# Three score buffers, one bank for the values and one shared bank for all side products

**Profiler page.** The page is one execution under the profiler, slowest core; times in us unless marked ns, Lnnn a source line. Parts: engine busy times, 40 slices in busy tenths (PEclk is TensorE's granted clock), DMA queues, the critical chain, the costliest instruction groups (busy, mean ns, idle before and its releaser), DMA issues. The chain is left out here.

```text
span 2159.4 us, 87147 instructions
## 1 busy us (share of the span) xinstructions
PE 1926.6 (89%) x34968; PEld 1104.9 (51%) x34968; DVE 1493.2 (69%) x1332; ACT 1543.5 (71%) x2243; POOL 1525.4 (71%) x818
## 2 busy tenths in 40 slices
PE   8499999999999999999999999989999999999666
PEld 4255555555555555555555555555555555555343
DVE  5467767676768677676767677767767676768654
ACT  6377777777777777777777777777877777777330
POOL 0077877777888878787778788877877787878210
PEclk9799999999999999999999999999999999999678
DMA  9701111111110111111111110111111111110365
GB/s 263 234 14 35 53 35 53 35 53 35 42 35 32 35 36 53 35 53 35 53 35 42 35 46 22 46 42 35 53 35 53 35 53 36 42 33 33 132 254 177
DMA packets 51121, 132.77 MB, mean 61 GB/s; under 512 B 10827, under 2 KB 11723, under 8 KB 49931
## 3 DMA queue, kind: packets, MB, share of 16 engines
q1 hardware_dynamic: 50459, 125.86, 19.0%
q10 hardware_dynamic: 240, 0.88, 0.1%
HBM read 77.89 MB, written 38.63 MB: 54 GB/s over the span
## 5 line engine op out<-in xcount | busy, mean ns | idle before, releaser
L619 POOL TENSOR_TENSOR sampled_acc_g<-sampled_acc_g,sampled_probs_g 128x768 f32<-128x768 f32 x672 | 1259.5, 1874 | 205.9 <-ACT sampled_probs_g L574 171.0
L768 DVE TENSOR_REDUCE sampled_acc_v<-sampled_probs_v 128x768 f32<-128x2304 f32 x288 | 809.0, 2809 | 274.3 <-PE sampled_y_ps L466 264.7
L445 PE MATMUL sampled_s_ps<-sampled_q,sampled_k 97*32 97x384 f16 x13840 | 900.0, 335 | 78.4 <-ACT sampled_probs_g L574 60.8
L574 ACT ACTIVATE sampled_probs_g<-sampled_s_ps 128x768 f32<-128x768 f32 x864 | 701.3, 812 | 210.7 <-PE sampled_s_ps L445 182.0
L574 ACT ACTIVATE sampled_probs_v<-sampled_s_ps 128x768 f32<-128x768 f32 x864 | 699.5, 810 | 175.9 <-PE sampled_s_ps L445 144.8
L445 PEld LDWEIGHTS sampled_s_ps<-sampled_q,sampled_k 97*32 97x32 f16 x13840 | 320.0, 97 | 403.4 <-ACT sampled_probs_g L574 199.3
L522 PE MATMUL sampled_y_ps<-sampled_probs_g,sampled_v 128*32 128x192 f32 x6912 | 452.2, 335 | 0.0
L522 PE MATMUL sampled_y_ps<-sampled_probs_v,sampled_v 128*32 128x192 f32 x6912 | 451.8, 336 | 0.0
L619 POOL TENSOR_TENSOR sampled_acc_g<-sampled_probs_g 128x768 f32<-128x768 f32 x96 | 175.3, 1826 | 192.4 <-ACT sampled_probs_g L574 192.4
L522 PEld LDWEIGHTS sampled_y_ps<-sampled_probs_g,sampled_v 128*32 128x32 f32 x6912 | 199.2, 112 | 123.6 <-issue 56.8
L522 PEld LDWEIGHTS sampled_y_ps<-sampled_probs_v,sampled_v 128*32 128x32 f32 x6912 | 199.0, 112 | 102.4 <-issue 29.8
(11 more groups left out here) (157 smaller groups left out, 1436.3 us busy)
## 6 DMA issues: line engine op xcount, KB each, us to landing
t_all<-sampled_t_now SPq DMA_DIRECT2D x17, 576.0 KB, 3.3
sampled_q<-qk_hi SPq DMA_DIRECT2D x66, 144.0 KB, 2.7
sampled_k<-qk_hi SPq DMA_DIRECT2D x66, 144.0 KB, 3.2
sampled_v<-v_scr SPq DMA_DIRECT2D x33, 288.0 KB, 3.8
x_in<-in_x SPq DMA_DIRECT2D x32, 288.0 KB, 4.5
sampled_feat<-in_x SPq DMA_DIRECT2D x32, 288.0 KB, 4.3
x_tok_scr<-sampled_x_tok SPq DMA_DIRECT2D x16, 576.0 KB, 4.9
out<-sampled_f_later SPq DMA_DIRECT2D x32, 288.0 KB, 4.3
```

The source lines that it names most:

```text
L445: last = nc.tensor.matmul(s_ps[t % 2][g * CI:(g + 1) * CI, b, 0:HALF], k[j][:, kt * P + g * CI:kt * P + (g + 1) * CI], q[j][:, cols], star ...
L574: nc.scalar.activation(probs_of(t).rearrange("p (b i) -> p b i", b=2), s_ps[t % 2][:, :, 0:HALF], ACT.Exp).then_inc(exp_done, 1)
L619: nc.gpsimd.tensor_tensor(acc[:, :], first, probs_of(t), ALU.add).then_inc(add_g, 2 if kt == 3 else 1)
L768: nc.vector.tensor_reduce(acc_v[done % BATCHES][:, :], probs_v[:, low:low + BATCH, :].rearrange("p r i -> p i r"), AX.X, ALU.add).then_inc ...
```

**Timings so far.**

| | before |
|---|---|
| time, median of 3 | 2165.64 us (2160.34 to 2168.0) |
| profiled execution: time, span | 2161.14 us, 2159.4 us |
| busy: TensorE, VectorE, ScalarE, GpSimd | 1926.6, 1493.2, 1543.5, 1525.4 us |
| exponentials (L574, two groups of 864) | 812 and 810 ns each |
| GpSimd additions (L619, x672) | 1874 ns each |
| VectorE sum of three tiles (L768, x288) | 2809 ns each |
| VectorE reciprocal (L731, x97) | 1350 ns each |
| ScalarE copy of a side bank (L547, 128x384, x96) | 491 ns each |

**Reference program.**

```python
q, k, v = proj(features, Wq, bq), proj(features, Wk, bk), proj(features, Wv, bv)
kb, vb = previous image's k, v;  ka, va = next image's k, v
def attend(kk, vv):
    f = jnp.einsum('nqd,nkd->nqk', q, kk)
    a = jax.nn.softmax(f, axis=-1)
    y = jnp.einsum('nqk,nkd->nqd', a, vv)
    z = jnp.einsum('nqd,cd->nqc', y, Wz) + bz
    return z.transpose(0, 2, 1).reshape(n, c, h, w)
x = attend(kb, vb) + attend(ka, va) + features
t = tokens(x)
t = t + linear_attention(layer_norm(t))
t = t + experts(layer_norm(t))
```

**Patch.** The score buffers become three (six banks), and TensorE makes scores three tiles ahead. The values keep one bank: after the first exponential of a block ScalarE copies the finished values of the former block to `y_raw`, and TensorE's first values product waits for that copy. One last bank serves every side unit, and denominators and output projection become side units (`den`, `z`) in it. A unit now waits until the one before it was read. The denominators are made ahead of the values product of their step instead of behind it, VectorE divides one step earlier, and ScalarE reads its units one step after they are made instead of two. Several places in the plan move by a few steps.

```diff
 RING = 12
+AHEAD = 3
 BATCH, BATCHES = 3, 3
 COLS = HW // 2
-DEN_AT, PROJECT_AT = 4, 11
 CHUNK = 384
...
-        recip, y_one = sb("recip", [P, QG]), sb("y_one", [P, QG])
+        y_raw, y_one = sb("y_raw", [P, QG]), sb("y_one", [P, QG])
         y_sum = sb("y_sum", [P, NSB, QG])
         chunks = 1 if sample else HW // CHUNK
         max_part = sb("max_part", [P, KT, chunks])
         shift = [sb(f"shift{j}", [P, KT], F16) for j in range(2)]
         rows = [sb(f"rows{j}", [KT, P], F16) for j in range(2)]
-        s_ps = [ps(f"s_ps{b}", [P, 2, 512]) for b in range(2)]
-        y_ps = [ps(f"y_ps{b}", [P, 512]) for b in range(2)]
-        u_ps = [ps(f"u_ps{b}", [P, 512]) for b in range(2)]
+        s_ps = [ps(f"s_ps{b}", [P, 2, 512]) for b in range(AHEAD)]
+        y_ps, u_ps = ps("y_ps", [P, 512]), ps("u_ps", [P, 512])
...
+        SHIFT_AT = ((7, 9, 19, 24, 26, 29), (70, 72, 74, 78, 80, 86))
         for j in range(2):
             for u, (kind, what) in enumerate(shift_units):
-                plan.append((j * PAIR_TILES + 9 + 32 * u // UNITS, kind, (1 - j, u, what), "v"))
-
-        IN_AT, SUM_AT, CENTRE_AT, SQUARE_AT = (15, 63), (20, 68), (22, 70), (27, 76)
-        VAR_AT, RSTD_AT, NORM_AT, BACK_AT = (34, 83), (39, 88), (42, 93), (46, 98)
+                at = SHIFT_AT[j][u] if sample else SHIFT_AT[j][0] + 28 * u // UNITS
+                plan.append((at, kind, (1 - j, u, what), "v"))
+
+        IN_AT, SUM_AT, CENTRE_AT, SQUARE_AT = (13, 64), (20, 70), (22, 71), (27, 76)
+        VAR_AT, RSTD_AT, NORM_AT = (34, 84), (38, 87), (41, 89)
+        BACK_AT = ((48, 50, 52), (92, 96, 98))
+        DEN_AT, PROJECT_AT = 4, 11
         for r in range(2):
             plan += [(IN_AT[r] + 2 * i, "in", (r, i), "a") for i in range(NT // 3)]
-            plan += [(BACK_AT[r] + 2 * i, "back", (r, i), "a") for i in range(NT // 3)]
-        plan += [(46, "gram", (), "v"), (49, "gram_v", (), "a"), (52, "mix", (), "v")]
-        plan += [(57 + 2 * c, "mixed", (c,), "v") for c in range(NCH)]
-        plan += [(104 + 2 * c, "logits", (c,), "v") for c in range(COLS // 2 // LCH)]
+            plan += [(BACK_AT[r][i], "back", (r, i), "a") for i in range(NT // 3)]
+        plan += [(44, "gram", (), "v"), (46, "gram_v", (), "a"), (54, "mix", (), "v")]
+        plan += [((56, 60, 62)[c], "mixed", (c,), "v") for c in range(NCH)]
+        plan += [(103 + 2 * c, "logits", (c,), "v") for c in range(COLS // 2 // LCH)]
+        plan += [(sbi * KT + DEN_AT, "den", (sbi,), "v") for sbi in range(SBS)]
+        plan += [(sbi * KT + PROJECT_AT, "z", (sbi,), "v") for sbi in (0, NSB + 1, NSB + 2)]
         plan.sort(key=lambda x: x[0])
...
-            former = plan[i - 2]
-            seen = reads_before(i - 1, former[3]) if i >= 1 else -1
-            if i < 2:
-                seen = i - 1
-            if former[3] == "v":
-                pe.wait_ge(read_v, n * L_V + (UNITS + seen))
+            if plan[i - 1][3] == "v":
+                pe.wait_ge(read_v, n * L_V + (UNITS + reads_before(i, "v")))
             else:
-                pe.wait_ge(read_a, n * L_A + seen)
+                pe.wait_ge(read_a, n * L_A + reads_before(i, "a"))
...
+            elif kind == "den":
+                last = denominators(pe, n, what[0])
+            elif kind == "z":
+                last = out_project(pe, n, what[0])
             last.then_inc(unit_ready, 1)
...
-                    last = nc.tensor.matmul(s_ps[t % 2][g * CI:(g + 1) * CI, b, 0:HALF],
+                    last = nc.tensor.matmul(s_ps[t % AHEAD][g * CI:(g + 1) * CI, b, 0:HALF],
                                             k[j][:, kt * P + g * CI:kt * P + (g + 1) * CI], q[j][:, cols],
                                             start=True, stop=True, skip_group_check=True)
             last.then_inc(s_ready, 1)
...
         def denominators(pe, n, sbi):
 
-            _, _, bank, acc = before(sbi)
             pe.wait_ge(sum_v, n * SUM_V + (BATCHES * sbi + 2))
             pe.wait_ge(add_g, n * ADD_G + (SUMS * sbi + RING // 2))
-            for i, part in enumerate(acc):
+            for i, part in enumerate(before(sbi)[2]):
                 for g in range(4):
-                    last = nc.tensor.matmul(bank[g * CI:(g + 1) * CI, QG:2 * QG], ones[:, :], part[:, g * QG:(g + 1) * QG],
+                    last = nc.tensor.matmul(u_ps[g * CI:(g + 1) * CI, 0:QG], ones[:, :], part[:, g * QG:(g + 1) * QG],
                                             start=i == 0, stop=i == BATCHES, skip_group_check=True)
-            last.then_inc(den_done, 1)
+            return last
 
         def out_project(pe, n, sbi):
-            _, s, bank, _ = before(sbi)
+
             pe.wait_ge(y_summed, projected(n, sbi) + 1)
             for g in range(4):
                 h, e = divmod(g, 2)
-                last = nc.tensor.matmul(bank[h * C:(h + 1) * C, e * QG:(e + 1) * QG], w_z[:, g, :], y_sum[:, s, :],
+                last = nc.tensor.matmul(u_ps[h * C:(h + 1) * C, e * QG:(e + 1) * QG], w_z[:, g, :], y_sum[:, before(sbi)[1], :],
                                         start=True, stop=True, skip_group_check=True)
-            last.then_inc(z_ready, 1)
+            return last
...
-            scores(0, 0)
-            scores(0, 1)
+            for t in range(AHEAD):
+                scores(0, t)
             with pe.Fori(0, IMAGES) as n:
                 for t in range(IMG_TILES):
                     j, tp = divmod(t, PAIR_TILES)
                     sbi, kt = divmod(t, KT)
 
                     pe.wait_ge(exp_done, n * IMG_TILES + (t + 1))
-                    if tp == PAIR_TILES - 2:
+                    if tp == PAIR_TILES - AHEAD:
                         pe.wait_ge(row_in[1 - j], n * 16 + (j + 2) * 16)
-                    scores(j if tp < PAIR_TILES - 2 else 1 - j, (tp + 2) % PAIR_TILES)
+                    scores(j if tp < PAIR_TILES - AHEAD else 1 - j, (tp + AHEAD) % PAIR_TILES)
                     for i, unit in enumerate(plan):
                         if unit[0] == t:
                             if unit[1] == "score" and unit[2][1] == 0:
@@ -514,25 +519,23 @@
                             if unit[1] == "row" and unit[2][1] == len(score_units):
                                 pe.wait_ge(shift_set, n * 2 + (j + 2))
                             wait_bank(pe, n, i)
-                            unit_products(pe, n, unit, bank_of(i))
+                            unit_products(pe, n, unit, u_ps)
 
                     if kt == 0:
-                        pe.wait_ge(y_free, n * SBS + (sbi + 1))
+                        pe.wait_ge(y_copied, n * SBS + (sbi + 1))
                     for g in range(4):
-                        last = nc.tensor.matmul(y_ps[sbi % 2][g * CI:(g + 1) * CI, 0:QG], v[j][:, kt, :],
+                        last = nc.tensor.matmul(y_ps[g * CI:(g + 1) * CI, 0:QG], v[j][:, kt, :],
                                                 probs_of(t)[:, g * QG:(g + 1) * QG],
                                                 start=kt == 0, stop=kt == KT - 1, skip_group_check=True)
                     last.then_inc(pv_done, 1)
-                    if kt == DEN_AT:
-                        denominators(pe, n, sbi)
-                    if kt == PROJECT_AT and before(sbi)[0] == 1:
-                        out_project(pe, n, sbi)
-            denominators(pe, IMAGES, 0)
-            out_project(pe, IMAGES, 0)
+            pe.wait_ge(read_v, IMAGES * L_V + UNITS)
+            denominators(pe, IMAGES, 0).then_inc(unit_ready, 1)
+            pe.wait_ge(read_v, IMAGES * L_V + (UNITS + 1))
+            out_project(pe, IMAGES, 0).then_inc(unit_ready, 1)
...
+        def keep_values(act, n, sbi):
+
+            act.wait_ge(pv_done, n * IMG_TILES + (sbi * KT + RING))
+            act.wait_ge(y_done, n * SBS + (sbi + 1))
+            nc.scalar.activation(y_raw[:, :], y_ps[:, 0:QG], ACT.Copy).then_inc(y_copied, 1)
...
-                                         s_ps[t % 2][:, :, 0:HALF], ACT.Exp).then_inc(exp_done, 1)
+                                         s_ps[t % AHEAD][:, :, 0:HALF], ACT.Exp).then_inc(exp_done, 1)
+                    if t % KT == 0:
+                        keep_values(act, n, t // KT)
                     for i, unit in enumerate(plan):
-                        if unit[0] == t - 2 and unit[3] == "a":
+                        if unit[0] == t - 1 and unit[3] == "a":
...
+        def wait_den(engine, n, sbi):
+
+            i = unit_at("den", sbi % SBS)
+            engine.wait_ge(unit_ready, n * L + (UNITS + i + 1 - (L if sbi < 0 else 0)))
...
-                            pool.wait_ge(den_done, n * SBS + (sbi + 1))
+                            wait_den(pool, n, sbi - 1)
...
+            elif kind == "den":
+                normalise(dve, n, what[0])
+            elif kind == "z":
+                residual(dve, n, what[0])
...
+        def normalise(dve, n, sbi):
+
+            j, s, _ = before(sbi)
+            den, recip = u_ps[:, 0:QG], u_ps[:, QG:2 * QG]
+            count = n * SBS + (sbi + 1)
```

(96 more changed lines are left out.)

1 line of the change is left out of this document (removed).

**Effect.** Slower: a run takes 13.8% more time than it did.

The changed kernel takes 2462.71 us (median of 4 runs, 2457.34 to 2467.81) against 2164.87 us for the kernel before on the same chip: a ratio of 1.1377, with an interval of 1.134 to 1.1414. It is 298 us slower.

A forecast was written before the change was run, and what follows sets the result against it. The loop was taken to be bound by a handshake between TensorE and ScalarE, not by either alone. 2165.6 - 120 (third buffer) + 38 (values copies) + 43 (side bank) = about 2127 us, between 2060 and 2190.

The forecast's parts named there:

- the 300 us of waits: Score weight loads waiting for exponentials, about 300 us over the loop, the most a third buffer can return; 40% taken, minus 120 us.
- GpSimd's additions hold long stretches: In the loop, GpSimd's additions take 1.87 us for each two tiles, so the third buffer won't return all the waits.
- the one side bank costs 43 us: Side bank held until VectorE, running in order, has read it: three stalls of 0.9 us an image, plus 43 us.
- values copied out of one bank cost 38 us: At each of 96 block changes ScalarE copies the values before the next exponential: 0.4 us lost each, plus 38 us.
- the other moves are free: Tacit: the work itself is unchanged but for the copies; no term was given for moved steps or earlier reads.
- The strongest way to the other side: Side bank stalls at most reductions, say 10 an image at 1 us: 160 us in place of 43; slower had chance 0.24.
- the 2245 us at worst: Whole-kernel time if the side bank stalls at most reductions, with denominators and a 1.35 us reciprocal also in VectorE's queue.

**Why the prediction was wrong.**

Forecast: 2127 us, faster by 1.8%. Measured: 2463 us, slower by 13.8%. The main cause is the one side bank. Every unit in it waits until VectorE or ScalarE has read the one before, and those engines read in their own order, behind sums of 2.8 us. With the plan of steps and the reads kept as in the kernel before, going from two score buffers and two side banks (2243.0 us) to three and one (2431.2 us) cost 188 us, although the third score buffer, priced with one side bank, gives 77 us back. It isn't the only cause, and its size depends on the rest. With the changed kernel's own steps and reads the same trade cost only 62 us (2401.1 to 2462.7); the moved steps and ScalarE's earlier reads in turn cost 158 us with two side banks (2243.0 to 2401.1), against 31 us with one (2431.2 to 2462.7). Stalls of different causes hide each other.

The steps of the prediction, one by one:

- **That TensorE and ScalarE hinder each other with two score buffers, and that a third returns part of the 300 us of waits** was right. The size was not: I took 120 us; a kernel that differs from the changed one only in having two score buffers took 2539.9 us against 2462.7, so it is 77 us. ScalarE did run ahead, but ran into side units that weren't yet made (312 us of such waits, 50 us before). That GpSimd's additions hold long stretches, a reason for taking only part of the 300 us, isn't in the traces: ScalarE waited 1.1 us for them before and 4.7 us after.
- **That the one side bank costs 43 us, from three stalls of 0.9 us an image**, is the step that failed. The wait was named and its size was wrong. Giving the units two banks, with two score buffers and all else equal, took the time from 2539.9 to 2401.1 us: 139 us with the new steps. With the old steps the loss was 188 us net of the third buffer; adding its 77 us, which was measured only with the new steps, gives an estimate of 265 us. TensorE's weight loads waited 335 us for VectorE ahead of side units, 66 us before; without the waits for normalised tokens it was 266 us against 19, and 68 us with two side banks and two score buffers. Three short stretches of an image, 10.7 us long together with two side banks and two score buffers, take 15.6 us with one side bank and 18.3 us in the changed kernel, so 4.9 to 7.6 us more, where I had three stalls of 0.9. I counted one obstacle in VectorE's queue; in fact division (2.0 us from the start of its first operation to the end of its last), sum (2.8 us) and read can stand in a row. Near 1080 us the shift product behind the denominators was made only when the division had ended, missed its place ahead of the sum, and the one behind it came 1.93 us late.
- **That values copied out of one bank cost 38 us** can't be judged alone. Copy, division ahead of the sum, and denominators and projections as side units cost 76 us together, with two side banks and the old plan. I left the last two out of the sum. Moving the sum ahead of the division there made it 20 us slower again (2262.9 us), so with the denominators in a side bank the old order returns nothing; the split is open.
- **That the other moves are free** was tacit, and wrong. ScalarE's reading of a unit one step after it is made, in front of the exponential that TensorE needs next, costs 46 us: with the reads one step later the changed kernel took 2416.6 us. The new steps of the plan cost 78 us in the kernel before (2245.5 us), where transposes moved from step 15 to 13 wait for a residual (steps 9-18 take 12.6 us instead of 8.9) and ScalarE for variances. In the changed kernel they cost nothing on balance: there the old steps with the later reads took 2431.2 us, 15 us more than the new ones, though steps 9-18 take 13.2 us there too.
- **The strongest way to the other side**, the side bank stalling at most sums, was named rightly, but priced at 160 us. Put in place of the 43 us it gives 2244 us with my other two terms, so the 2245 us at worst held nothing for the denominators and the division that I named beside it, and nothing for the moved steps.

One path through the measured kernels leads from 2165 us before to the changed kernel; it adds up by construction, and only the sizes of its parts are findings (in the runs beside 2243.0 it took 2167.4, hence 76 above and 78 here): plus 78 for denominators, projections and values (2243.0); plus 188 for one side bank in place of two, the third score buffer included (2431.2); minus 15 for the new steps (2416.6); plus 46 for the earlier reads (2462.7). On the other path the same 78 us are followed by 158 us for new steps and earlier reads with two side banks (2401.1), and then by 62 us for the banks (2462.7).

That the queue of VectorE is how the bank costs is seen in the timeline, where a product of 0.40 us held the bank for 3.7 us behind a sum, and supported by a pair: with its sums over one tile instead of three, leaving out two thirds of the even tiles, the changed kernel fell by 191 us, the kernel before by 74 us. The difference of 117 us isn't the bank alone, as the division order, the steps and the score buffers differ too.

**What to carry to other kernels.**

Before a buffer is taken from one producer-consumer pair for another, price how long it is held: not the read's own time, but everything that stands ahead of the read in the reader's queue. A bank with 0.4 us of matmuls and 0.7 us of reading was held 3.7 us here. A deeper buffer on one handshake is worth only what the waits at the others leave; and a reader that has been given a lead should not wait for a side unit in front of work that is ready (46 us here). And changes that stall the same engines have no price of their own: the same trade of banks cost 188 us beside one plan of steps and 62 us beside another.

**What the runs showed of the hardware that was not expected.**

In the changed kernel TensorE's granted clock fell to 0.66 on average over 5 us, after 3.90 us of idleness; a values product then took 0.87 us in place of 0.53. A stall of that length was followed by slower work as well, though over the loop it made only 0.96 against 0.98.
